# Alternating PSUM and inner tiles between the slices of a mixture feed-forward loop

## The diff under test

Even and odd slices use different tiles. The first matmul writes `pb1` or `pb2` in place of `pb0`, the Relu writes one of two `inner` tiles, and the second matmul writes `pb3` or `pb4` in place of `pb3` alone. The waits for the readers of these tiles go back two slices in place of one. The order of instructions on every engine stays as it was, and so do `inter_sb`, its store and the weight loads.

```diff
-            inner_sb = pb.enter_context(nc.sbuf_tensor("inner_sb", [64, 128], BF16))
+            inner_sb2 = [pb.enter_context(nc.sbuf_tensor(f"inner_{i}", [64, 128], BF16)) for i in range(2)]
...
+                relu_cnt = {0: em.cnt["s"], 1: em.cnt["s"]}
+                inter_cnt = {0: em.cnt["v"], 1: em.cnt["v"]}
                 for j in range(16):
...
                     for el in range(4):
                         es = j * 4 + el
+                        par = es % 2
+                        pi = pb1 if par == 0 else pb2
+                        po5 = pb3 if par == 0 else pb4
                         tF1 = E("t", [
-                            lambda t, kc=kc, el=el, buf=buf: t.matmul(
-                                pb0[0:64, 128:256],
+                            lambda t, kc=kc, el=el, buf=buf, pi=pi: t.matmul(
+                                pi[0:64, 0:128],
...
-                        ], waits={"v": vGather, "g": gw, "s": em.cnt["s"]})
-                        sR = E("s", [lambda s, es=es: s.activation(
-                            inner_sb[:], pb0[0:64, 128:256], AF.Relu, bias=biasT_sb[:, es:es + 1])],
+                        ], waits={"v": vGather, "g": gw,
+                                  "s": relu_cnt.get(par, 0)})
+                        sR = E("s", [lambda s, es=es, pi=pi, par=par: s.activation(
+                            inner_sb2[par][:], pi[0:64, 0:128], AF.Relu,
+                            bias=biasT_sb[:, es:es + 1])],
                             waits={"t": tF1})
+                        relu_cnt[par] = sR
                         tF2 = E("t", [
-                            lambda t, hf=hf, el=el, buf=buf: t.matmul(
-                                pb3[:, hf * 512:hf * 512 + 512], inner_sb[:],
+                            lambda t, hf=hf, el=el, buf=buf, po5=po5, par=par: t.matmul(
+                                po5[:, hf * 512:hf * 512 + 512], inner_sb2[par][:],
...
-                        ], waits={"s": sR, "v": em.cnt["v"]})
-                        E("v", [lambda v, el=el: v.tensor_copy(
-                            inter_sb[:, el * 1024:(el + 1) * 1024], pb3[:, 0:1024])],
+                        ], waits={"s": sR, "v": inter_cnt.get(par, 0)})
+                        E("v", [lambda v, el=el, po5=po5: v.tensor_copy(
+                            inter_sb[:, el * 1024:(el + 1) * 1024], po5[:, 0:1024])],
                           waits={"t": tF2, "y": em.cnt["y"]})
+                        inter_cnt[par] = em.cnt["v"]
```

## The program it belongs to

```python
perm = (logits == max(logits, axis=-3)).astype(x.dtype)
sel = einsum('...btd,...btes->...besd', grouped, perm)
inner = relu(einsum('...besd,desf->...besf', sel, f1) + bias)
inter = einsum('...besf,esfd->...besd', inner, f2)
out = einsum('...besd,...btes->...btd', inter, perm)
```

## The kernel as it stood

| what | value |
|---|---|
| time, median of 2 runs | 6152.01 us (6150.43 to 6153.59) |
| time of the profiled execution | 6153.77 us |
| its span, slowest core | 6152.2 us (cores 6117.0 to 6152.2) |
| TensorE busy | 2043.8 us, 33% |
| VectorE busy | 1816.9 us, 30% |
| ScalarE busy | 1408.3 us, 23% |
| group stage of the first half | about 4361 to 4650 us of the span |
| group stage of the second half | up to 5885 us of the span |
| in 4361 to 4636 us: TensorE busy, granted clock, DMA share, traffic | 103.0 us of 275, 0.50, 0.54, 96 GB/s |

### Profiler output for the unedited kernel

How to read it: one execution, slowest core, us unless ns; L and a number is a source line. 1 busy time by engine, 2 the same in 40 slices (tenths; PEclk the granted TensorE clock), 3 DMA queues, 4 the chain that set the end, 5 groups by cost and what they waited for, 6 DMA issues and landing times.

```text
span 6152.2 us, 67212 instructions; the slowest of 8 cores (6117.0 to 6152.2 us)
## 1 busy us (share of the span) xinstructions
PE 2043.8 (33%) x28832; PEld 1253.6 (20%) x28902; DVE 1816.9 (30%) x2294; ACT 1408.3 (23%) x1443; POOL 59.7 (1%) x85
## 2 busy tenths in 40 slices
PE   2334433433433433334333433222332222223322
PEld 0232232232232232232232231000111000001100
DVE  2343343343343343343243243222221012222210
ACT  1211221211211211311311312333321023333300
POOL 0000000000000000000000000000000000000000
PEclk9556556556556556556556555555555555555555
DMA  4000000000000000000000000000454410005544
GB/s 70 1 1 21 1 1 21 1 2 21 1 2 21 1 1 21 1 1 21 1 1 21 1 1 11 9 7 7 70 96 99 111 41 9 7 7 96 96 108 111
DMA packets 92213, 172.36 MB, mean 28 GB/s; under 512 B 5824, under 2 KB 38672, under 8 KB 87824
## 3 DMA queue, kind: packets, MB, share of 16 engines
q1 hardware_dynamic: 44032, 125.84, 7.0%
q0 software_dynamic: 47888, 42.21, 5.2%
HBM read 151.44 MB, written 58.72 MB: 34 GB/s over the span
## 4 chain that ended last, share of the span: by engine, by line
PE 34%; DVE 22%; ACT 20%; DMA 15%; issue 8%; DVEq 1%; SPq 0%; ACTq 0%; POOLq 0%
DMA x1t_sb<-x1d 5%; DMA interd<-inter_sb 4%; PE psB L438 4%; PE psB L406 3%; PE psC L412 3%; ACT L419 3%; ACT L735 3%; DVE A L452 3%; PE psB L326 2%; PE pb L725 2%; PE psA L313 2%; PE psC L326 2%; ACT B L419 2%; PE psA L587 2%; PE pb L807 2%
## 5 line engine op out<-in xcount | busy, mean ns | idle before, releaser
L406 PE MATMUL psB<-A,B 64*64 64x64 bf16 x5120 | 272.6, 238 | 490.1 <-ACT B L419 386.0
L419 ACT ACT_TABLE_LOAD x128 | 164.2, 1283 | 926.1 <-PE psC L412 926.1
L406 PEld LDWEIGHTS psB<-A,B 64*64 64x64 bf16 x5120 | 255.8, 151 | 507.0 <-issue 507.0
L421 DVE CAST A<-psB 128x1024 bf16<-128x1024 f32 x160 | 196.0, 1225 | 524.3 <-PE psC L412 441.3
L782 DVE CAST inter_sb<-pb 128x1024 bf16<-128x1024 f32 x128 | 156.8, 1225 | 540.1 <-DMA interd<-inter_sb 276.5
L735 ACT ACT_TABLE_LOAD x128 | 164.2, 1283 | 565.2 <-PE pb L725 565.2
L487 ACT ACT_TABLE_LOAD x64 | 82.1, 1283 | 852.5 <-PE psC L482 852.5
L772 ACT ACT_TABLE_LOAD x128 | 164.2, 1283 | 474.1 <-PE pb L764 474.1
L326 PE MATMUL psB<-wk_sb,xn_fm 128*128 128x512 bf16 x504 | 181.0, 445 | 256.3 <-DVE kb_tm L354 246.6
L776 PE MATMUL pb<-f,inner_sb 64*128 64x512 bf16 x256 | 129.2, 606 | 405.7 <-DVE inter_sb L782 208.1
L438 PE MATMUL psB<-A 64*64 64x64 bf16 x5120 | 170.1, 238 | 274.0 <-DVE A L452 219.1
(11 more groups left out here) (162 smaller groups left out, 4588.1 us busy)
## 6 DMA issues: line engine op xcount, KB each, us to landing
interd<-inter_sb SPq DMA_DIRECT2D x32, 1024.0 KB, 9.3
f1a<-interd SPq DMA_DIRECT2D x32, 1024.0 KB, 7.7
x_sb<-x SPq DMA_DIRECT2D x16, 1024.0 KB, 7.0
x1t_sb<-x1d SPq DMA_DIRECT2D x64, 256.0 KB, 5.2
f<-f2w POOLq DMA_DIRECT2D x32, 512.0 KB, 5.6
out<-yfbuf SPq DMA_DIRECT2D x32, 512.0 KB, 2.6
x1d<-x_sb SPq DMA_DIRECT2D x16, 512.0 KB, 3.6
f1a<-f1w POOLq DMA_DIRECT2D x16, 512.0 KB, 10.2
```

The source lines that it names most:

```text
L406: sq_fns.append(lambda t, k=k, h=h, par=par: t.matmul(psB[par:par + 64, h * 64:h * 64 + 64], B_bufs[k][par:par + 64, h * 64:h * 64 + 64], ...
L419: E("s", [lambda s, k=k: s.copy(B_bufs[k + 1][:], psC[:, 0:1024])], waits={"t": tS})
L421: vM = E("v", [lambda v, k=k: v.tensor_copy(A_bufs[k + 1][:], psB[:, 0:1024])], waits={"t": tS})
```

## Timing with the edit

Run time went down by 1.7%.

The changed kernel takes 6046.69 us (median of 9 runs, 6035.44 to 6065.56) against 6150.4 us of the kernel before (8 runs). The ratio is 0.9828, with a 95% interval of 0.9809 to 0.9848. That is 1.7% faster, and within 2%. The profiled execution took 6055.84 us, its span is 6054.3 us, and the spans of the cores run from 6021.5 to 6054.3 us. On the core profiled before the change, the last eviction of the first half starts at 4700.1 us; so the stage that the table before the change puts at 4361 to 4650 us runs to about 4701 us.

A forecast was written before the change was run, and what follows sets the result against it. The prediction took each group's store-and-eviction chain as the bound, 20.9 us per period, with the serial weight loads next. From 6152 us it took 120 and added 7: 6039 us, 8 times in 10 between 6025 and 6070.

The forecast's parts named there:

- The main cause: Second slice's output matmul per group: its 6.96 us wait for the only output tile goes, 29 times before the change.
- the cause of the wait is the store, not the eviction: First eviction of each group: released by the previous group's store from the single staging tile; store wait 9.2 us.
- the other tiles do nothing: First matmul's second PSUM tile and second inner tile: alone no gain; the Relu wait stays, 4.0 us per slice.
- The sum: Whole kernel: 6152 us less 120 us of slice cycles, plus 7 us for the weight loads, gives 6039 us.
- the ceiling: Expert groups: one slice cycle of 4.0 us leaves each of about 30 periods, at most 120 us.
- That term: Serial weight loads, 15.8 us plus gaps against a 16.9 us period, sharing DMA engines with the store: 7 us given back.
- The way to the other side: Loads and store: denser DMA traffic stretches them over 4 us a group, no gain, about 6160 us; no separate chance given.

## Review

### Why the prediction was right

The forecast was 6039 us (6025 to 6070), with a chance of 0.84 of staying within 2%; measured were 6046.69 us, a ratio of 0.9828 (0.9809 to 0.9848).

**The main cause.** Before the change, the output matmul of the second slice of each group of four waited for the single output PSUM tile. That tile was freed by the first slice's eviction, and the eviction waited for the DMA store of the group before, because the SBUF staging tile of the evictions was single. TensorE sat some 7 us at that point, once per group. With a second output tile the second slice is computed within the store wait. In the group shown after the change, the fourth eviction starts 6.5 us after the first in place of 10.5 us, so one slice cycle of 4.0 us leaves the period; on the mean of 30 periods it is 3.6 us. With only the output tile alternating, the kernel took 6043.79 us (ratio 0.9831), the whole gain; with only the tiles of the first matmul and the Relu alternating it took 6151.42 us (ratio 1.0007), none.

**That the cause of the wait is the store, not the eviction.** This step is shown too. The kernel before with a second staging tile, and each store split into two of half the size, took 6026.63 us, and the changed kernel with the same staging 6029.49 us. Without the store wait, the new tiles give nothing, and in neither trace does an output matmul wait for an eviction.

**That the other tiles do nothing.** The prediction said that TensorE takes first and second matmul of each slice in turn, so that each second matmul still waits for its own Relu. In the trace after, a slice still takes 4.0 us (4438.92 to 4442.91 from one output matmul to the next), and the first matmul of the next slice starts only when the output matmul before it is done (4434.67, against 4433.73 + 1.01 = 4434.74 by the modelled end). The Trainium skill, on the page "PSUM — Partial Sum Buffer", section "Engine vs sequencer instructions", states that matmuls start and complete in program order; this trace agrees. With another order of the two matmuls these tiles might be of use; that was not tried.

**The sum.** The prediction took 120 us as the ceiling, one slice cycle of 4.0 us in each of 30 periods, and gave back 7 us because the two weight loads of a group run in series and nearly fill the new period. In the profiles the stage fell from 648.2 to 539.9 us on the mean of the cores, so 108.3 us, or 3.61 us per period. TensorE's waits behind the first group of each half account for it (means of the 8 cores): the output matmuls' waits for an eviction, as far as they exceed the 1.99 us that the Relu takes anyway, fell from 144.3 to 22.6 us, 121.7 us less, and the first matmuls' waits for the second weight load grew from 0.6 to 14.1 us. So the ceiling was sized right, and what came back was 13.5 us where 7 us were set. That term had no working behind it; its sign and place were right, its size was about half.

Why the loads bind is in the trace too. They take 10.3 + 5.4 us with gaps, and are issued 0.6 us behind a group's start; with the store wait removed by the second staging tile, nothing but the Relu and these loads made TensorE wait in the stage, and the period still was 16.9 us, not 16.0. The store's chain after the change is as long: in the group shown 9.37 us of store wait, 6.47 us from the first to the fourth eviction and 1.23 us for the fourth make 17.1 us. Two chains of nearly one length take turns in ending last. On one core, the first half of the changed kernel took 281.4 us with 17.2 us of waits for the second load, the second half 267.7 us with 1.0 us. What the loads cost by themselves stays open: a group that starts late waits less for its eviction, so part of the 13.5 us would else have been a wait for the store, and no run changed the loads alone.

These stage times are of one profile each. The kernel with only the tiles of the first matmul and the Relu alternating, as fast as the one before, had a stage of 637.2 us in place of 648.2 us, so 108.3 us is uncertain by some 11 us.

**The 8 us between 6039 and 6047.** The forecast started from 6152.0 us and took off 113 us; the medians of the runs are 6150.4 and 6046.69 us, 103.7 us apart. The start was 1.6 us too high, the stage as profiled gave 4.7 us less than forecast, and the other 4.6 us are not placed; they are small against the spread of the runs (6035 to 6066 us for the changed kernel). How such a spread can arise is seen in the profiled execution, which took 6055.84 us: there the first eviction came 9.1 us later than in the profile before, a delay that arose in the attention part, which the change does not touch. With the output tile alone alternating, the first eviction came at 4365.4 us, as before the change (4364.9).

**The way to the other side** was that denser DMA traffic would stretch the loads and the store and take all of it back. It did not: in the profile after, the medians are 9.2 us for the store (9.3 before) and 10.3 and 5.4 us for the loads (10.2 and 5.6).

### What to carry to other kernels

Before adding a second PSUM tile, follow the wait for the first one to its end: here the eviction that freed the tile was itself waiting for a store, and a second tile in PSUM or a second staging tile in SBUF removed the same wait (ratios 0.983 and 0.981, and 0.981 with both). Double-buffering a tile between two steps that the engine issues one after the other, each waiting for the other engine in between, gives nothing (ratio 1.0007) while the order of the instructions stays. Before adding up a saving per iteration, look for the next chain of nearly the same length: here the two serial weight loads, about 17.0 us from one group's start to the next, kept every variant at a period of 16.9 us or more on the mean, where the slices alone would take 16.0 us.

### What the runs showed of the hardware beyond that

The transfers did not get longer when the period fell by 17%: the 1 MB store has a median of 9.3 us before and 9.2 us after, beside a weight load that it overlaps in both. The same bytes move in less time, about 95 to 103 GB/s per core before and 111 to 122 GB/s after in the stage, and the busy share of the DMA engines rises from between 0.51 and 0.56 to between 0.61 and 0.70.

An eviction of 128x1024 whose source is ready starts directly behind another one: the three in a row take 3.71 us, 1.22 us each by the mean.

Before every Relu of the stage ScalarE loads its table again, 128 times at 1.28 us, and the load starts only when the first matmul is done (4431.82 us in the group shown). So it lies in the slice cycle and is about a third of its 4.0 us. The change leaves it in place, and no run took it out.

TensorE's granted clock in this stage was 0.50 of full speed before, the lower of its two levels (1.2 and 2.4 GHz), and 0.50 to 0.51 on all cores after, though the stage was shorter.
